# Eight weight transfers issued two per step over four attention steps instead of all in one step

### Which function is being tuned?

```
x: (4, 1024, 1024)   ctx: (4, 1024, 1024)                       # f32
x = x + einsum('emk,enk->emn', q_act(layernorm(x)), q_weight(ctx))
h = layernorm(x)                                                # 4096 rows of 1024
scores  = sigmoid(h @ router_w)                                 # 32 experts
top 4 of 8 groups, then top 8 experts per row, weights * 2.5
routed  = sum over the 8 picks of  w * (silu(h @ w_gate[e]) * (h @ w_up[e])) @ w_down[e]
shared  = silu(h @ sw_gate) * (h @ sw_up) @ sw_down             # inner width 1024
x = x + routed + shared
```

### What does the change do?

SyncE's step TT + 3 issued all eight quarter transfers of the first two matrices, four each. Now steps TT + 3 to TT + 6 issue two each: the first matrix in the first two of these steps, the second in the last two. The place within the step is the same, behind the residual loads and the row load. `by_quarters` takes the quarters to issue as an argument.

```diff
-            def by_quarters(c, rows):
+            def by_quarters(c, rows, qs=range(QB)):
 
                 of = rows.rearrange("(q k i) n -> q i k n", q=QB, i=QP)
-                for q in range(QB):
+                for q in qs:
                     sp.dma_start(chunk(c, I)[q * QP:(q + 1) * QP], of[q]).then_inc(s_raw[c], 16)
...
-                if s == TT + 3:
+                if TT + 3 <= s < TT + 7:
                     sp.wait_ge(s_cT, 2 * TT)
-                    shared_set(0, 0, shared_w[0])
-                    shared_set(0, 1, shared_w[1])
+                    c, half = divmod(s - TT - 3, 2)
+                    by_quarters(c, shared_w[c][:, 0:I], (2 * half, 2 * half + 1))
```

### Where does the old version spend its time?

How to read it: one execution, slowest core, us unless ns; L and a number is a source line. 1 busy time by engine, 2 the same in 40 slices (tenths; PEclk the granted TensorE clock), 3 DMA queues, 4 the chain that set the end, 5 groups by cost and what they waited for, 6 DMA issues and landing times.

```text
span 6309.1 us, 95699 instructions
## 1 busy us (share of the span) xinstructions
PE 6157.5 (98%) x28267; PEld 5098.1 (81%) x28269; DVE 2343.7 (37%) x3562; ACT 1989.1 (32%) x3511; POOL 2980.2 (47%) x2744
## 2 busy tenths in 40 slices
PE   5998999999999999999999999999999999999998
PEld 4887778888878888888888888888888888888887
DVE  7884545322223322343323333333233333343231
ACT  6774211221222222232322222223233333243221
POOL 6672002555144544544545445454454444554544
PEclk9999999999999999999999999999999999999999
DMA  3544322432255544565555555555576666576333
GB/s 120 167 157 138 97 59 61 104 63 63 60 105 100 104 82 82 106 141 103 105 100 106 102 102 106 100 105 104 99 146 124 121 121 122 106 163 121 65 61 60
DMA packets 309154, 654.98 MB, mean 104 GB/s; under 512 B 86814, under 2 KB 119584, under 8 KB 309088
## 3 DMA queue, kind: packets, MB, share of 16 engines
q0 software_dynamic: 155296, 322.67, 30.2%
q1 hardware_dynamic: 153792, 331.53, 20.1%
HBM read 441.39 MB, written 210.34 MB: 103 GB/s over the span
## 4 chain that ended last, share of the span: by engine, by line
PE 94%; DMA 2%; DVE 1%; issue 1%; POOL 1%; ACT 1%; SPq 0%; DVEq 0%; POOLq 0%; ACTq 0%
PE bank L1188 30%; PE bank L1190 30%; PE bank L1189 30%; PE bank L1327 2%; PE bank L1183 1%; DMA idx_g<-slots 1%; PE bank L1237 1%; DMA scr<-tokens 0%; POOL scr L437 0%; DMA tokens<-scr 0%; DMA scr<-tokens,idx_q 0%; POOL w_raw L387 0%; POOL w_raw L391 0%; ACT w_raw L601 0%; DMA out_dram<-scr 0%
## 5 line engine op out<-in xcount | busy, mean ns | idle before, releaser
L1190 PE MATMUL bank<-w_hi,xT_lo 128*128 128x512 f32 x5856 | 2289.5, 391 | 0.0
L1188 PE MATMUL bank<-w_hi,xT_hi 128*128 128x512 f32 x5600 | 2221.6, 397 | 15.3 <-issue 10.4
L1189 PE MATMUL bank<-w_lo,xT_hi 128*128 128x512 f32 x5600 | 2183.7, 390 | 0.0
L437 POOL DMA_INDIRECT scr<-tokens,idx_q x1088 | 1079.3, 992 | 482.3 <-issue 242.6
L1190 PEld LDWEIGHTS bank<-w_hi,xT_lo 128*128 128x128 f32 x5856 | 1102.7, 188 | 237.3
L1188 PEld LDWEIGHTS bank<-w_hi,xT_hi 128*128 128x128 f32 x5600 | 1054.9, 188 | 226.5 <-issue 19.5
L1189 PEld LDWEIGHTS bank<-w_lo,xT_hi 128*128 128x128 f32 x5600 | 1056.1, 189 | 209.7
L461 POOL DMA_INDIRECT out_dram<-row_out,idx_s x270 | 466.5, 1728 | 1533.7 <-ACT row_out L697 1524.4
L1188 PE MATMUL bank<-w_hi,hT 128*128 128x512 f32 x2928 | 1145.3, 391 | 10.1 <-issue 6.0
L1189 PE MATMUL bank<-w_lo,hT 128*128 128x512 f32 x2928 | 1141.8, 390 | 0.0
L1190 PE MATMUL bank<-w_hi,hT 128*128 128x512 f32 x2672 | 1041.6, 390 | 0.0
(11 more groups left out here) (195 smaller groups left out, 3920.3 us busy)
## 6 DMA issues: line engine op xcount, KB each, us to landing
w_raw<-in_L_ffn_w_gate_dram SPq DMA_DIRECT2D x128, 512.0 KB, 8.7
w_raw<-in_L_ffn_w_up_dram SPq DMA_DIRECT2D x128, 512.0 KB, 16.9
w_raw<-in_L_ffn_w_down_dram SPq DMA_DIRECT2D x32, 2048.0 KB, 7.9
scr<-tokens SPq DMA_DIRECT2D x64, 512.0 KB
out_dram<-row_out POOLq DMA_DIRECT2D x64, 512.0 KB, 14.1
scr<-tokens,idx_q POOLq DMA_INDIRECT x1088, 2.8
scr<-in_x_dram SPq DMA_DIRECT2D x32, 512.0 KB, 5.9
out_dram<-row_out SPq DMA_DIRECT2D x32, 512.0 KB, 8.1
```

Source lines behind the costliest of these rows:

```text
L437: pool.indirect_dma_start(out=row_in[:, r * QH:(r + 1) * QH], out_offset=None, in_=token_quarters, in_offset=bass.IndirectOffsetOnAxis(ap= ...
L1188: pe.matmul(dst, xs[0], ws[0], start=first, stop=False)
L1189: pe.matmul(dst, xs[0], ws[1], start=False, stop=False)
L1190: return pe.matmul(dst, xs[1], ws[0], start=False, stop=last)
```

### How long did it take before?

| what | before |
|---|---|
| median of 3 runs | 6307.79 us (6306.77 to 6310.64) |
| profiled execution, its own time | 6310.63 us |
| span of the profiled execution | 6309.1 us |
| TensorE busy | 6157.5 us, 98% of the span |
| ScalarE busy | 1989.1 us, 32% |
| VectorE busy | 2343.7 us, 37% |
| GpSimd busy | 2980.2 us, 47% |
| hardware DMA queue | 331.53 MB, 20.1% of 16 engines |

### Did it help?

New time over old: 0.9984, so close to no change.

The kernel after takes 6300.11 us (median of 22 runs, 6295.46 to 6303.84), against 6308.2 us of the kernel before in the same sessions: ratio 0.9984, 95% interval 0.9978 to 0.999. That is 8.1 us less by the medians, or 0.13%; the ratio, taken over all runs, stands for 0.16%, or 10 us, and its interval for 6 to 14 us. 6298 us was forecast, within 0.2% the likeliest outcome.

What follows compares the result with a forecast made beforehand. TensorE was taken to set the pace in the last attention steps and to bound the later stage. 19.3 us saved less about 8 less about 1.5 gave near 10 us: 6298 us, range 6288 to 6306.

Steps and rivals of the forecast that it cites:

- The long step: Last attention steps: one step takes 34.6 us, 19.3 more than its neighbour, because ScalarE waits for a store behind 4.2 MB.
- 1.05 MB ahead of a store: SyncE's queue, four successive stores: 1.05 MB is 5.8 us at 181 GB/s; delay of a store put at about 5 us.
- slack: Stores of normalised rows: some 2 us of each store's delay were estimated to be hidden.
- The step with the first row load: Third of the four steps, already 17.0 us: nothing of the delay is hidden, loss about 5 us more.
- Three of the four steps: Last attention steps, all but the third: each loses about 2 to 3 us to the weights ahead of its store.
- a lower clock after the new gaps: TensorE in the last attention steps: about 1.5 us lost to a lower clock.
- The sum: Whole change: 19.3 us saved less about 8 less about 1.5 of lower clock, near 10 us.
- The first matrix: Weights loaded in the last attention steps: lands a few us later, still before ScalarE splits it.
- The feared slower way: First matrix's second half comes late for ScalarE; four steps lose 5 to 6 us each, 23 lost for 19.3 saved, 6312 us.
- What is saved was to stay saved: Later stage after attention: bound by TensorE, so the time saved in the attention steps is kept.

### Why was the prediction right, and which step missed?

The main cause: a store of normalised rows waits its turn behind whatever SyncE issued ahead of it, and ScalarE, and TensorE behind it, wait for that store to land. Before, 4.2 MB of weights stood ahead of one store, which landed 20.7 us after its issue and left ScalarE idle for 19.72 us. After, 1.05 MB stands ahead of each of four stores, and ScalarE's waits are 3.42, 0.58, 6.28 and 0 us. So the change took 8.1 us of the 17.7 us that leaving the bytes out gives; the rest is still lost behind the pairs. TensorE's waits for a normalisation fall with ScalarE's; over the whole execution before (engine, line, what it waited for: us in total, times, longest):

```profile
PE bank L1183 <- ACT scr L614: 17.4, 2, 16.9
```

and after:

```profile
PE bank L1183 <- ACT scr L614: 4.6, 3, 3.5
```

That it is the place in the queue, and not the traffic, was shown by issuing the same pairs right behind the stores: 6291.36 us, ratio to the kernel before 0.9973 (0.9963 to 0.9983). With all eight transfers at once behind the stores, so without any spreading, the time was 6295.66 us. Leaving out 31 of 32 parts of the transfers gave 6289.78 us, so pairs in the right place come within 2 us of having almost no bytes at all.

The Trainium skill, page "DMA: Bandwidth & Descriptors", section "Queues, rings and completion order", states that on each DMA engine the descriptors of a queue are consumed in ring order. The runs agree: the same store landed 11.7 us after its issue with a pair ahead of it, and 6.6 us after with the pair behind it.

Point by point:

- The long step was read as the store's wait, worth 19.3 us over its neighbour. Right: the whole stretch is 19.6 us shorter when the bytes are left out.
- 1.05 MB ahead of a store was to delay it by about 5 us, of which some 2 us are slack (time by which the store may land later before ScalarE waits). The delay was right: the first, second and fourth store landed 11.7, 10.4 and 9.0 us after their issue with a pair ahead, and 6.6, 4.7 and 4.6 us with it behind. The slack was right in the first step only, where ScalarE waited 3.42 us and so hid about 2; it waited 0.58 us in the second and not at all in the fourth. The first store also has a load of `x` (L297) ahead of it that the later ones have not: in the kernel before, a store with that load ahead landed after 6.4 us, one without it after 4.5. Whether this is the whole difference in slack was not tried.
- The step with the first row load was to lose about 5 us more. Right in size: it took 22.1 us instead of 17.0, or 17.4 with the bytes left out. With that step left free of weights its wait of 6.28 us was gone, but the waits of four other steps changed by -0.5, 1.4, 1.4 and 3.6 us, and the time of 6300.21 us (ratio to the kernel before 0.9985, 0.9976 to 0.9994) is not told apart from the change's.
- Three of the four steps were to lose 2 to 3 us each. Beside the same steps with the bytes left out (14.8, 15.9 and 16.8 us) the first lost 3.5 us, the second 2.2 and the fourth nothing (18.3, 18.1 and 16.7 us). The fourth is the term that was mis-sized: its store landed 9.0 us after its issue at 575.35, ahead of the normalisation at 585.51, and its clock of 0.91 is no lower than the 0.90 with the bytes left out. The second step's loss is not its store's wait of 0.58 us in the main: TensorE was busy 16.85 us in it at a clock of 0.88, against 15.34 us at 1.00.
- About 1.5 us were put down for a lower clock after the new gaps. Near: products of 128x512 at the lower clock were 30 after and 20 before in these steps. They start 0.43 us apart instead of 0.23, so ten more cost 2.0 us. They lie inside the step times above and do not come on top of them.
- The sum took about 8 us for what the steps lose. Its own terms, 2 to 3 us in three steps and 5 us in the third, make 11 to 14 us; with the 1.5 us of clock that leaves 4 to 7 us saved, 6301 to 6304 us, and not 10 us and 6298. The steps lost 10.3 us, the lower clock included. So the sum came near by luck: the slip made up for a fourth step that lost nothing and for a clock that was counted beside the steps.
- The first matrix was to land before ScalarE splits it. Right: in the kernel after the first split starts at 547.82 with no idle time before it, straight behind the normalisation and the next centring. The feared slower way, in which it comes late, did not occur.
- What is saved was to stay saved, as the later stage is bound by TensorE. By the traces 10.1 us are saved up to the experts' first activation, and the medians differ by 8.1 us; this is not settled. The interval of the ratio (6 to 14 us) holds both. In the trace after, the expert stage has one added wait of TensorE, 1.42 us at 1223.42, for rows that VectorE split late, having waited for their load. The profiled executions of the other kernels gain between 3 us more and 3 us less than their stretches, so whether any of it is given back as a rule stays open.

### What carries over to other kernels?

In a queue that is shared by bulk loads and by small transfers on which an engine waits, place the bulk directly behind the small transfer of its step, not ahead of it: here that took the gain from 8 us to 16, and gave 12 with all eight transfers still in one step. Price a bulk load by what stands behind it: its bytes at the rate of that stretch (here about 5 us per MB), less the slack of the transfer that follows, which differed here from 2 to 5 us between steps. Look for the same pattern elsewhere in the queue: in the kernel after, the third matrix (L269) still stands ahead of a later store, which lands 10.0 us after its issue and leaves ScalarE idle for 5.63 us, though TensorE waits for that normalisation only 0.5 us; what moving it would give was not tried. When a wait is labelled only as issue time, add the landing time to the issue of each transfer that the line's semaphore could mean; the sum that meets the start names it.

### What was not expected of the hardware?

TensorE's granted clock fell after gaps that were short. In the kernel after, two idle times of 0.64 and 1.46 us around one group of transposes were followed by ten products at 1.2 GHz. TensorE's windows there (us, busy us, PEclk, DMA share, GB/s):

```profile
529.80:532.80 3.00, 1.02 (x4) 0.62 0.01 3
532.80:537.20 4.40, 4.37 (x10) 0.50 0.49 136
537.20:541.20 4.00, 4.00 (x22) 0.98 0.90 188
```

Ten products in 4.4 us, then 22 in 4.0 us: that gap cost about 2 us of clock on top of its own 2.1 us. A single gap is not always harmless: one of 0.87 us, with the pairs behind the stores, was followed by products at 2.4 GHz, but one of 1.25 us before 550.87, in the kernel after, by eight at 1.2 GHz. In the kernel before, idle times of 16.94 and 1.36 us around the same transposes were followed by only 12 products at the lower clock. So a long gap and a short one cost about the same in clock, which is why one gap cut into several gives back part of what it saves. The Trainium skill, page "TensorE: Matmul & The Clock Gate", section "What's actually happening", describes these two levels, and that activity releases the higher one; the 0.50 and 0.98 above agree.

Traffic alone did not slow the store or TensorE: with 4.2 MB behind the stores a step ran at 260 GB/s in 14.80 us, as long as with the bytes left out, and its store landed 6.9 us after its issue, against 6.4 us in the kernel before one step ahead of the first weights.
